# Loading x in two transfers of 64 rows, one first on each DMA queue

**Profile.** One profiled execution on the slowest core, in us unless ns is written; L12 is line 12 of the kernel. 1 busy time (PEld: TensorE's weight loads), 2 busy tenths in 40 slices (PEclk: granted clock), 3 DMA queues, 4 the chain that ended last, 5 costly groups with the idle time before them and its releaser, 6 DMA issues.

```text
span 35.3 us, 757 instructions; the slowest of 8 cores (34.1 to 35.3 us)
## 1 busy us (share of the span) xinstructions
PE 30.8 (87%) x268; PEld 23.3 (66%) x268; DVE 21.9 (62%) x73; ACT 16.2 (46%) x49; POOL 7.8 (22%) x29
## 2 busy tenths in 40 slices
PE   0999949989969999899999989999999999999300
PEld 1333056969435455495678669999999999999100
DVE  0000533495999999994780362488898988984300
ACT  0096000450599999999993003890068426000000
POOL 3894060000398779200000005300000000000000
DMA  0039926579989999975000000000000000000020
GB/s 0 0 96 340 207 49 159 187 260 372 356 345 395 296 345 336 326 296 196 30 0 0 0 0 0 0 0 9 0 0 0 0 19 0 0 0 0 0 57 17
DMA packets 1587, 4.14 MB, mean 117 GB/s; under 512 B 176, under 2 KB 1200, under 8 KB 1200
## 3 DMA queue, kind: packets, MB, share of 16 engines
q1 hardware_dynamic: 1296, 3.77, 33.6%
q10 hardware_dynamic: 288, 0.33, 2.6%
HBM read 4.03 MB, written 0.07 MB: 116 GB/s over the span
## 4 chain that ended last, share of the span: by engine, by line
PE 54%; DVE 18%; ACT 10%; DMA 9%; issue 2%; DVEq 0%
PE ps L356 10%; PE ps L402 10%; PE ps L366 10%; DMA x_sb<-in_x 9%; ACT prob L432 8%; DVE minus_masked L504 8%; PE ps L252 4%; PE ps L240 4%; DVE minus_top L512 3%; PE ps L258 3%; PE ps L280 2%; DVE probT L518 2%; PE ps L349 1%; ACT probT L438 1%; PE ps L278 1%
## 5 line engine op out<-in xcount | busy, mean ns | idle before, releaser
L252 PE MATMUL ps<-ident,prob 128*128 128x128 f32 x32 | 5.3, 287 | 0.6 <-ACT prob L428 0.3
L270 PE MATMUL ps<-const-bfloat16-1.0 128*32 128x512 bf16 x11 | 4.7, 561 | 0.8 <-PEq L648 0.8
L252 PEld LDWEIGHTS ps<-ident,prob 128*128 128x128 f32 x32 | 3.3, 140 | 3.0 <-ACT prob L428 1.8
L428 ACT ACTIVATE prob<-minus_masked,minus_top 128x256 f32<-128x256 f32 x8 | 4.0, 494 | 1.4 <-DVE minus_top L504 1.4
L356 PE MATMUL ps<-x1cT,wu_sb 128*128 128x128 f32 x32 | 4.1, 278 | 0.0
L366 PE MATMUL ps<-x2T,wg_sb 128*128 128x128 f32 x32 | 4.1, 275 | 0.0
L464 ACT ACTIVATE gate<-ps 128x512 f32<-128x512 f32 x4 | 2.4, 598 | 3.5 <-PE ps L366 3.5
L356 PEld LDWEIGHTS ps<-x1cT,wu_sb 128*128 128x128 f32 x32 | 3.8, 192 | 0.0
L366 PEld LDWEIGHTS ps<-x2T,wg_sb 128*128 128x128 f32 x32 | 3.8, 192 | 0.0
L402 PE MATMUL ps<-wd_sb,hid 128*128 128x128 f32 x32 | 3.8, 276 | 0.0
L432 ACT ACTIVATE prob<-ps,minus_top 128x256 f32<-128x256 f32 x8 | 3.7, 476 | 0.1
(11 more groups left out here) (107 smaller groups left out, 44.0 us busy)
## 6 DMA issues: line engine op xcount, KB each, us to landing
wu_sb<-in_wuT SPq DMA_DIRECT2D x1, 1088.0 KB, 9.4
wg_sb<-in_wgT SPq DMA_DIRECT2D x1, 1088.0 KB, 11.8
wd_sb<-in_wdT SPq DMA_DIRECT2D x1, 1088.0 KB, 13.9
k_in<-in_kpack ACTq DMA_DIRECT2D x1, 192.0 KB, 3.4
mask_sb<-in_mask ACTq DMA_DIRECT2D x1, 128.0 KB, 3.8
o_in<-in_opack SPq DMA_DIRECT2D x1, 80.0 KB, 3.9
row_sb<-in_rows SPq DMA_DIRECT2D x1, 80.0 KB, 6.7
q_in<-in_qpack SPq DMA_DIRECT2D x1, 66.0 KB, 3.5
```

Source lines behind the costliest of these rows:

```text
L252: last = nc.tensor.transpose(t_place(j, i)[:, c, :], prob[:, j, i, c * P:(c + 1) * P], ident[:, :])
L270: nc.tensor.matmul(ps[0:ROWS, bank, :], ones[:, 0:ROWS], ones, start=True, stop=True, skip_group_check=True)
L428: nc.scalar.activation(prob[:, j, i, :], minus_masked[:, j, i, :], ACT.Exp, scale=-1.0, bias=minus_top[:, j, i:i + 1], accum_out=z[:, h:h ...
```

**Timings so far.**

| what | value |
|---|---|
| time, median of 3 runs | 36.87 us (36.66 to 36.89) |
| the profiled execution's own time | 37.01 us |
| its span on core 0, the slowest | 35.3 us |
| spans of cores 1 to 7 | 34.5, 34.4, 34.9, 34.1, 34.6, 34.4, 34.6 us |
| x lands, us from its issue, cores 0 to 7 | 3.0, 2.9, 2.8, 2.8, 2.5, 2.4, 2.5, 2.0 |
| first score matmul (L240) starts, core 0 / core 3 | 7.46 / 7.05 us |
| V weights (`wv_sb`) in core 3's chain of waits | issued at 1.68 us, 4.69 us long |
| share of the span busy, PE / DVE / ACT / POOL | 87% / 62% / 46% / 22% |

**Task.**

```python
xn = _layernorm(x)                                  # x: (4, 256, 128)
Q, K, V = xn @ w_q.T, ctx @ w_k.T, ctx @ w_v.T      # split in 16 heads of 8
scores = where(mask == 0, -1e9, Q @ K.T / sqrt(8))
x = x + (softmax(scores) @ V) @ w_o.T + b_o
h = _layernorm(x)
x = x + ffn(h)                                      # router, 32 experts (8 chosen), shared expert
```

**Patch.** x is loaded by two transfers of 64 rows each. The first stays at the head of the SyncE queue, the second stands at the head of the ScalarE queue, ahead of the K pack. Both add 16 to the same semaphore, so the two engines that wait for x wait for 32.

```diff
         @block.sync
         def _(sp):
-            sp.dma_start(x_sb[:, :], x).then_inc(d_x, 16)
+            sp.dma_start(x_sb[0:64, :], x[0:64, :]).then_inc(d_x, 16)
             sp.dma_start(q_in[:, :], qpack).then_inc(d_q, 16)
...
-            pool.wait_ge(d_x, 16)
+            pool.wait_ge(d_x, 32)
             pool.wait_ge(d_rows, 16)
...
         @block.scalar
         def _(act):
+            act.dma_start(x_sb[64:P, :], x[64:P, :]).then_inc(d_x, 16)
             act.dma_start(k_in[:, :], kpack).then_inc(d_k, 16)
             act.dma_start(mask_sb[:, :], mask).then_inc(d_mask, 16)
...
-            dve.wait_ge(d_x, 16)
+            dve.wait_ge(d_x, 32)
             link(nc.vector.bn_stats(stats[:, :], x_sb[:, :]))
```

**Forecast.** Core 0, slowest, was taken as bound by its chain from the load of x, falling from 35.3 to about 34.8 us, leaving core 3 slowest at 34.9; 36.87 - 0.4 = 36.5 us, range 36.05 to 37.05.

**Outcome.** Run time went up by 6.4%.

The change makes the kernel slower: 39.30 us in median of 7 runs (38.76 to 39.38) against 36.87 us (36.59 to 36.94), a ratio of 1.064 with a 95% interval of 1.059 to 1.069. The profiled execution took 39.01 us, its slowest core is now core 1 with a span of 37.3 us. In it cores 1 and 3 of one die show a lower mean clock than the others; the ratio is taken from executions without such a difference between the dies, which took 38.76 to 39.30 us.

The account below looks back on a forecast made before the run.

Parts of the forecast that it names:

- an earlier x: Load of x at the start of core 0: expected some 0.4 to 0.5 us earlier with half the bytes per queue.
- The step that failed: the K pack: K pack load, issued about 0.40 us later, still 3.4 us to landing: lands at 4.6 us, K product need not wait.
- the sum: Whole kernel: 36.87 us before, minus 0.4 us for x landing earlier, gives 36.5 us.
- TensorE is free from 4.39 us on core 0: Eight matmuls on constants end at 4.39 us, the transpose starts at 4.87; x landing earlier gives at most 0.48 us.
- The strongest way to the other side: K pack takes 4.69 us, lands at 5.9; K product 0.6 us later, about 37.5 us; slower by over 1%: chance 0.15.
- the row of the K pack: Profile row of transfers for the K pack in the kernel before: it landed 3.4 us after its issue.
- the V weights' 4.69 us on one core: Time the V weights' load took on core 3, used as the K pack's time in the slower case.

**Why the prediction was wrong.**

The forecast was 36.5 us: 0.4 us gained by an earlier x, with a K pack that lands at 4.6 us and is not waited for. Measured were 39.30 us, 2.43 us more than before.

**The step that failed: the K pack.** The forecast let it keep the 3.4 us from issue to landing that it had on core 0, and moved only the issue by 0.40 us. The issue moved by 0.60 us, to 1.39, and the time to landing rose to 5.0 us on the slowest core, so that the pack landed at 4.8 to 6.4 us, against 3.2 to 4.2 before. That is the main cause of the outcome: the kernel before, unchanged except that the K pack was issued 0.6 us later, took 38.56 us against 36.74, 1.82 us of loss (a ratio of 1.050, against 1.064 for the change) with x whole and nothing ahead of the pack in its queue. The remaining 0.5 us or so is not attributed; with x split by columns, where the issue of x is short again, the ratio was 1.050 too. In the traces 6 to 13 of the pack's 128 packets a core take over 0.4 us with the change (none or one before), with medians of 0.6 to 1.3 us by core, and the pack has landed only when the last packet is through. Slow packets also come when nothing else is left to load on the core: with all that follows the pack held back it landed at 4.7 to 5.4 us.

Why they are slow stays open. The 64-row form is not needed for it (x split by columns instead: 38.83 us), nor a place behind another load in the queue (the delay alone), nor the loads behind the pack (the later ones held back: 39.44 us); a load of 192 KB put ahead of it made fewer packets slow and the landing no earlier. Two things were not tested: whether it is the moment of issue that counts or coming after another load of the core, since in every version some load was issued at 0.8 us; and what the other seven cores, which load at the same time, have to do with it.

**A cost that the sum did not have: TensorE's clock.** While TensorE waits for the pack it has nothing to do, and afterwards it can work at the lower level of its clock (1.2 and not 2.4 GHz): on the slowest core the granted clock was 0.50 from 7 to 10 us, after idle times of 0.91 and 1.14 us, and sixteen score matmuls took 2.09 instead of 1.24 us. With six matmuls on constants put into the wait, and the pack as late as ever, the kernel took 38.03 us; by the ratios to the kernel before on the same chip (1.037 against 1.064) that gives back about 1.0 of the 2.43 us. As the six matmuls also hold up the K product on most cores, the clock's share is at least that, and the late pack's own share is at most the other 1.4 us. Not every wait leads there: in the profiled execution of the change core 3 was idle for 0.23 and 1.43 us and then took 2.18 us for its scores, core 4 was idle for 1.43 us and took 1.24; what decides is not shown. The kernel before had both paces already: its K product took 0.85 us on core 0, the core that the forecast was worked out on, and 0.43 us on core 1. The Trainium skill, "TensorE: Matmul & The Clock Gate", Part 1, says of this clock that "the default state is throttled, and activity releases the throttle"; the rows agree: the granted clock was 0.50 after the wait on the slowest core, and with the wait filled the sixteen scores took 1.24 us on all cores.

**The gain that did not come: x.** The forecast had x slowed by the K pack beside it, and the runs agree: with the pack issued 0.6 us later and x whole, x landed at 2.6 to 3.2 us instead of 2.8 to 3.8. But split into two halves of rows on two queues x landed at 3.1 to 3.9 us, and VectorE started on it at 3.91 us on the slowest core. The Trainium skill, "DMA: Bandwidth & Descriptors", Rules for kernel authors, says of two transfers to disjoint partition halves "Don't bother"; the runs agree, with no gain for x and a loss for what comes behind. That TensorE is free from 4.39 us on core 0 was read rightly, and bounds what an earlier x could have given.

**The strongest way to the other side** that the prediction named, a K pack that lands at 5.9 us, was the right mechanism, but priced at 37.5 us. On five of eight cores it landed at 5.9 to 6.4 us. What the price lacked is mainly the clock: core 4, where the pack landed at 6.2 us and the scores kept their pace, had a span of 35.8 us, only 0.5 above the slowest span before, and core 1, where it landed at 6.4 and they did not, 37.3. And the chance given to it was too small, since the row of the K pack was taken as a property of the transfer, and not of when it was issued.

**What to carry to other kernels.**

At the start of a kernel the order of the loads is part of the critical path: a transfer's time to landing, read from a trace, holds for its place and moment of issue, so a load that is moved back must be priced with the landing times of late loads (here the V weights' 4.69 us on one core), not with its own. Gains for a load that others hide, here at most 0.48 us, are not worth moving a load that stands just as near to the path. And where TensorE waits at the start, a few spare matmuls in the wait show a lower bound of what the clock costs.

**What the runs showed of the hardware that was not expected.**

Issuing a load of 64 rows took 0.54 to 0.58 us on either queue, against 0.36 to 0.41 us for 128 rows at the same place, and with the change the transfer issued right behind it took longer as well (the K pack 0.73 us on the slowest core). With a split by columns, 128 rows each, the K pack behind it was issued in 0.45 to 0.46 us.

A mean clock of 1.000 can hide slow matmuls. With the K pack delayed only, the slowest core took 1.22 us for the K product and 1.93 us for the sixteen score matmuls at a mean clock of 1.000, while core 0 of that execution took 1.20 us for the scores. But the trace has no clock record of the slowest core before 9.74 us, where one begins at the full level, in the middle of these scores; core 0's begins at 4.05 us. A stretch without a record counts as 1.000 in that mean. The transpose on the slowest core, at 4.33 us, had already taken 0.48 us, against 0.30 on core 1 with the change, whose record shows the full level there. So TensorE there seems not to have fallen in the wait but not yet to have risen, though no record shows the lower level itself. The durations of matmuls say more here than the mean clock of a core.
